# A quantised feed-forward stage rewritten: prelude by quarters, squares and scaling on ScalarE, pairs of tiles overlapped, clip and subtraction in one pass

**Profile.** How to read it: one execution, slowest core, us unless ns; L and a number is a source line. 1 busy time by engine, 2 the same in 40 slices (tenths; PEclk the granted TensorE clock), 3 DMA queues, 4 the chain that set the end, 5 groups by cost and what they waited for, 6 DMA issues and landing times. The chain is left out here.

```text
span 1701.4 us, 28320 instructions
## 1 busy us (share of the span) xinstructions
PE 1338.8 (79%) x8134; PEld 1035.4 (61%) x8134; DVE 1149.0 (68%) x2491; ACT 842.1 (49%) x1961; POOL 852.8 (50%) x983
## 2 busy tenths in 40 slices
PE   5999999556882799999999999545787774526994
PEld 4888888454661699999999998311232222224663
DVE  5777774654336576676767766679999986974444
ACT  4777775522321466666666766474554541311221
POOL 4555553323664566665656665413667662033552
PEclk9999999767996799999999999866999996557997
DMA  3222221420112100000000000100000002020113
GB/s 84 64 68 63 64 67 33 105 75 25 45 40 77 35 22 19 19 21 17 21 17 17 21 18 1 33 0 1 0 1 0 0 0 99 1 75 22 37 39 89
DMA packets 91971, 61.07 MB, mean 36 GB/s; under 512 B 13554, under 2 KB 86135, under 8 KB 91888
## 3 DMA queue, kind: packets, MB, share of 16 engines
q1 hardware_dynamic: 86320, 50.60, 10.8%
q0 software_dynamic: 4992, 9.32, 2.1%
q10 hardware_dynamic: 576, 0.13, 0.0%
HBM read 43.19 MB, written 17.73 MB: 36 GB/s over the span
## 5 line engine op out<-in xcount | busy, mean ns | idle before, releaser
L633 POOL TENSOR_TENSOR x_probs<-x_probs,x_recip_den 128x578 f32<-128x578 f32 (+1 forms) x192 | 213.6, 1112 | 227.7 <-DVE x_recip_den L541 227.7
L1748 POOL TENSOR_TENSOR ss_states_c<-ss_states,ss_c_rows 128x1024 f32<-128x1024 f32 x64 | 151.3, 2365 | 94.6 <-DVE ss_states L1716 86.3
L1666 PE MATMUL ss_y_ps<-ss_states_c,all_ident 128*128 128x512 f32 x256 | 135.1, 653 | 45.6 <-POOL ss_states_c L1748 36.6
L310 PE MATMUL x_probs_T_ps<-all_ident,x_probs 128*96 128x128 f32 (+2 forms) x1152 | 158.9, 274 | 10.8 <-DVE x_probs_T_lo L560 4.2
L560 DVE TENSOR_TENSOR x_probs_T_lo<-x_probs_T_ps,x_probs_T_hi 97x768 fp32r<-97x768 f32 x128 | 122.4, 956 | 48.7 <-ACT x_probs_T_hi L424 46.1
L424 ACT ACTIVATE x_probs_T_hi<-x_probs_T_ps 97x768 fp32r<-97x768 f32 x128 | 103.8, 811 | 101.7 <-PE x_probs_T_ps L310 101.7
L310 PEld LDWEIGHTS x_probs_T_ps<-all_ident,x_probs 128*96 128x96 f32 (+2 forms) x1152 | 133.9, 136 | 26.0 <-issue 11.8
L1716 DVE TENSOR_TENSOR_SCAN ss_states<-ss_decay,ss_drive 128x1024 f32<-128x1024 f32 x64 | 146.0, 2282 | 0.0
L415 ACT ACTIVATE x_probs<-x_scores,x_neg_max 128x289 f32<-128x289 f32 x256 | 125.6, 499 | 4.5 <-DVE x_neg_max L534 3.2
L323 PE MATMUL x_values_ps<-x_probs_T_hi,x_ctx_rows_hi 96*128 96x256 f32 (+1 forms) x384 | 119.1, 310 | 1.2 <-DVE x_probs_T_lo L560 0.8
L275 PE MATMUL x_keys_T_ps<-all_QT,all_M 128*128 (+1 forms) x768 | 108.8, 287 | 13.0 <-PEq L735 6.6
(11 more groups left out here) (433 smaller groups left out, 3590.2 us busy)
## 6 DMA issues: line engine op xcount, KB each, us to landing
x_ctx_rows<-in_ctx SPq DMA_DIRECT2D x64, 96.0 KB
kv_a<-x_normed_rows SPq DMA_DIRECT2D x64, 96.0 KB
x_ctx_rows<-kv_a SPq DMA_DIRECT2D x64, 96.0 KB
moe1w_w_in_T<-in_moe_w_in_T SPq DMA_DIRECT2D x8, 512.0 KB, 6.9
x_ctx_rows<-in_ctx SPq DMA_DIRECT2D x64, 32.5 KB
kv_b<-x_normed_rows SPq DMA_DIRECT2D x64, 32.5 KB
x_ctx_rows<-kv_b SPq DMA_DIRECT2D x64, 32.5 KB
moe0w_w_in_T<-in_moe_w_in_T SPq DMA_DIRECT2D x8, 256.0 KB, 4.4
```

The costliest lines, as they stand in the source:

```text
L310: last = pe.transpose(Tp[0:rows[c], o // 512, o % 512:o % 512 + P], Pr[:, par(j), r, cols[c]:cols[c] + rows[c]], w["ident"][:])
L633: pool.tensor_tensor(Pr[:, par(j)], Pr[:, par(j)], RD[:, par(j), :].rearrange("p (r o) -> p r o", o=1).to_broadcast([P, 2, KEYS]), ALU.mul ...
L1666: last = pe.matmul(Yp[:, h, :], w["ident"][:], HC[:, i % 2, h, :], start=(n == 0), stop=(n == NS - 1))
L1748: pool.tensor_tensor(HC[:, i % 2], H[:, i % 2], both(cs[:, i % 2, :]), ALU.mult).then_inc(s_hc, 1)
```

**Starting point.**

| what | value |
|---|---|
| three executions | 1704.49 / 1710.11 / 1711.82 us |
| the profiled execution's own time; its span | 1703.17 us; 1701.4 us |
| busy over the span: PE, DVE, ACT, POOL | 1338.8, 1149.0, 842.1, 852.8 us |
| this stage: projection and first statistics | 1406.0 to 1417.7 us of the span |
| first norm, scaling, rounding, transposes | 1417.7 to 1436.5 us |
| the eight pairs | 1436.5 to 1487.7 us |
| last statistics, second norm, next block's norm | 1487.7 to 1507.0 us |
| granted TensorE clock in the eight pairs | 0.53 of full speed |

**Computes.**

```python
def rmsnorm(x, w):
    return x * rsqrt(mean(x * x, axis=-1) + 1e-6) * w

def bitlinear(x, w):                       # int8-like activations, ternary weights
    ws = maximum(mean(abs(w)), 1e-5)
    wq = clip(round(w / ws), -1, 1) * ws
    xm = maximum(max(abs(x), axis=-1), 1e-5)
    xq = clip(round(x * (127 / xm)), -128, 127) * (xm / 127)
    return xq @ wq.T

h = rmsnorm(x + mamba_block(x), norm1_w)   # 2048 x 128
gate = sigmoid(bitlinear(h, gate_w))       # 2048 x 512
up = bitlinear(h, up_w)                    # 2048 x 512
f = bitlinear(gate * up, down_w)           # 2048 x 128
out = rmsnorm(h + f, norm2_w)              # x += out, then the last mixture of experts
```

**Patch.** The statistics of both norms become Square activations with an accumulated sum on ACT. The first norm, maximum, scaling and rounding run by quarters, with the scaling as an Identity activation on ACT. In the pairs the scaling also moves to ACT, the clip below at -128 is dropped and the clip above joins the subtraction in one pass, the product's buffers are doubled, and the rounding of pair i-1 and the residual sum of pair i-2 follow the product of pair i. The squares of the second norm go between the pairs on ACT.

```diff
-        stats = sb("out_stats", [P, 2, NT, 6])
-        mv = sb("out_mean_var", [P, 2, NT, 2])
+        sq = sb("squares", [P, TQ, D])
...
-        gu = sb("gate_up", [P, 2, FD])
-        g2 = sb("gate_up_rounded", [P, 2, FD])
+        gu = sb("gate_up", [P, 4, FD])
+        g2 = sb("gate_up_rounded", [P, 4, FD])
...
-            for k, measured, done in ((0, s_ms, s_rs), (1, s_ms2, s_rs2)):
+            for k, done in ((0, s_rs), (1, s_rs2)):
                 for q in range(Q):
-
                     c = slice(q * TQ, (q + 1) * TQ)
-                    pool.wait_ge(measured, q + 1)
-                    link(pool.tensor_tensor(ms[:, k, c], mv[:, k, c, 0], mv[:, k, c, 0], ALU.mult))
-                    link(pool.tensor_tensor(ms[:, k, c], ms[:, k, c], mv[:, k, c, 1], ALU.add))
+                    pool.wait_ge(s_ms, k * Q + q + 1)
                     link(pool.tensor_tensor(ms[:, k, c], ms[:, k, c], eps[:], ALU.add))
                     pool.tensor_tensor(rs[:, k, c], ms[:, k, c], w["minus_half"][:, 0:TQ],
                                        ALU.pow).then_inc(done, 1)
...
-            pe.wait_ge(s_q, 1)
-            for k in range(2):
-                for i in range(8):
-                    t = 8 * k + i
-                    last = pe.transpose(tb[:, k, i * P:(i + 1) * P], qb[:, t, :], idb[:])
+
+            def tokens_T(q):
+                pe.wait_ge(s_q, q + 1)
+                wait(pe, s_qT, q - 1)
+                for i in range(TQ):
+                    last = pe.transpose(tb[:, q % 2, i * P:(i + 1) * P], qb[:, q * TQ + i, :], idb[:])
                 last.then_inc(s_tm, 1)
...
+            def gate_up(i):
+                for t in (2 * i, 2 * i + 1):
+                    pe.wait_ge(s_qT, t // TQ + 1)
+                    wait(pe, s_gate, t)
+                    pe.matmul(gp[:], qT[:, t * P:(t + 1) * P], wq[:, 0, :], start=True, stop=True).then_inc(s_gm, 1)
+                    wait(pe, s_gu, t - 1)
+                    pe.matmul(up[t % 2][:], qT[:, t * P:(t + 1) * P], wq[:, 1, :], start=True,
+                              stop=True).then_inc(s_um, 1)
+
+            def down(i):
+                pe.wait_ge(s_gq, i + 1)
+                if i == 0:
+                    pe.wait_ge(s_qT, Q)
+                for t in (2 * i, 2 * i + 1):
...
+            for q in range(Q):
+                tokens_T(q)
+            gate_up(0)
+            for i in range(NP):
+                if i + 1 < NP:
+                    gate_up(i + 1)
+                if i >= 1:
+                    down(i - 1)
+            down(NP - 1)
...
+            def squares(k, q):
+                if k == 0:
+                    act.wait_ge(s_yout, q + 1)
+                else:
+                    act.wait_ge(s_dout, TQ * (q + 1))
+                wait(act, s_ms, k * Q + q)
+                for i in range(TQ):
+                    t = q * TQ + i
+                    last = act.activation(sq[:, i, :], R[:, t, :], ACT.Square, scale=float(D) ** -0.5,
+                                          accum_out=ms[:, k, t:t + 1])
+                last.then_inc(s_ms, 1)
+
+            def scaled(q):
+                act.wait_ge(s_am, q + 1)
+                for t in range(q * TQ, q * TQ + TQ):
+                    last = act.activation(qa[:, t, :], Hn[:, t, :], ACT.Identity, scale=ar[:, 0, t:t + 1],
+                                          bias=rnd[:, 0:1])
+                last.then_inc(s_qa, 1)
+
+            def tokens_T(q):
+                act.wait_ge(s_tm, q + 1)
+                act.activation(qT[:, q * NQ:(q + 1) * NQ], tb[:, q % 2, 0:NQ], ACT.Copy).then_inc(s_qT, 1)
+
+            def gates(i):
+                for t in (2 * i, 2 * i + 1):
+                    act.wait_ge(s_gm, t + 1)
+                    wait(act, s_gu, t - 1)
+                    act.activation(gate[:, t % 2, :], gp[:], ACT.Sigmoid, scale=sc[:, 0, t:t + 1]).then_inc(s_gate, 1)
+
+            def second_scaled(i):
+                act.wait_ge(s_gam, i + 1)
+                wait(act, s_gq, i - 1)
+                for t in (2 * i, 2 * i + 1):
+                    last = act.activation(g2[:, t % 4, :], gu[:, t % 4, :], ACT.Identity, scale=ar[:, 1, t:t + 1],
+                                          bias=rnd[:, 0:1])
+                last.then_inc(s_ga, 1)
+
+            def second_T(i):
+                for t in (2 * i, 2 * i + 1):
                     act.wait_ge(s_gtm, t + 1)
                     wait(act, s_dm, t - 1)
                     act.activation(gT[:, t % 2].rearrange("p c t -> p (c t)"), tb[:, t % 2, 0:FD],
                                    ACT.Copy).then_inc(s_gT, 1)
 
+            act.wait_ge(s_po, 1)
+            for q in range(Q):
+                squares(0, q)
+            for q in range(Q):
+                scaled(q)
+                if q >= 1:
+                    tokens_T(q - 1)
+            tokens_T(Q - 1)
+            gates(0)
+            for i in range(NP + 1):
+                if i + 1 < NP:
+                    gates(i + 1)
+                if i < NP:
+                    second_scaled(i)
+                if i >= 1:
+                    second_T(i - 1)
+                if i >= 4 and i % 2 == 0:
+                    squares(1, i // 2 - 2)
+            squares(1, Q - 1)
+
...
-            def rounded(dst, src, width):
-
-                lo, hi = width
-                link(dve.tensor_scalar(src, src, ROUND + lo, ROUND + hi, ALU.max, ALU.min))
-                return dve.tensor_scalar(dst, src, ROUND, None, ALU.subtract)
-
-            def measure(k, q, sem):
-
-                for t in range(q * TQ, q * TQ + TQ):
-                    last = dve.bn_stats(stats[:, k, t, :], R[:, t, :])
-                link(last)
-                for t in range(q * TQ, q * TQ + TQ):
-                    last = dve.bn_aggr(mv[:, k, t, :], stats[:, k, t, :])
-                last.then_inc(sem, 1)
+            def whole(dst, src):
+
+                return dve.tensor_scalar(dst, src, ROUND + 127.0, ROUND, ALU.min, ALU.subtract)
+
+            def reciprocal(k, c):
+
+                link(dve.tensor_scalar(am[:, k, c], am[:, k, c], 1e-5, None, ALU.max))
+                link(dve.reciprocal(ar[:, k, c], am[:, k, c]))
+                return dve.tensor_scalar(ar[:, k, c], ar[:, k, c], 127.0, None, ALU.mult)
...
-                dve.wait_ge(s_yout, q + 1)
-                measure(0, q, s_ms)
-            for t in range(NT):
...
-                last = dve.tensor_scalar(qa[:, t, :], Hn[:, t, :], ar[:, 0, t:t + 1], ROUND, ALU.mult, ALU.add)
-            link(last)
-            for k in range(2):
-                link(dve.tensor_scalar(sc[:, k, :], am[:, 0, :], wscale[:, k:k + 1], 1.0 / 127, ALU.mult, ALU.mult))
-            rounded(qb[:], qa[:], (-128.0, 127.0)).then_inc(s_q, 1)
...
+            def first_whole(q):
+                a, b = q * TQ, q * TQ + TQ
+                dve.wait_ge(s_qa, q + 1)
+                whole(qb[:, a:b, :], qa[:, a:b, :]).then_inc(s_q, 1)
+
+            for q in range(Q):
+                a, b = q * TQ, q * TQ + TQ
+                dve.wait_ge(s_rs, q + 1)
+                for t in range(a, b):
+                    last = dve.scalar_tensor_tensor(out=Hn[:, t, :], in0=R[:, t, :], scalar=rs[:, 0, t:t + 1],
+                                                    in1=w["norm1_row"][:], op0=ALU.mult, op1=ALU.mult)
+                link(last)
+                link(dve.tensor_reduce(am[:, 0, a:b], Hn[:, a:b, :], AX.X, ALU.max, apply_absolute_value=True))
+                reciprocal(0, slice(a, b)).then_inc(s_am, 1)
+                for k in range(2):
+                    dve.tensor_scalar(sc[:, k, a:b], am[:, 0, a:b], wscale[:, k:k + 1], 1.0 / 127, ALU.mult, ALU.mult)
+                if q >= 1:
+                    first_whole(q - 1)
+            first_whole(Q - 1)
+
+            def second(i):
+                t0 = 2 * i
+                wait(dve, s_ga, i - 1)
+                for t in (t0, t0 + 1):
                     dve.wait_ge(s_gate, t + 1)
                     dve.wait_ge(s_um, t + 1)
-                    dve.scalar_tensor_tensor(out=gu[:, t % 2, :], in0=up[t % 2][:], scalar=sc[:, 1, t:t + 1],
+                    dve.scalar_tensor_tensor(out=gu[:, t % 4, :], in0=up[t % 2][:], scalar=sc[:, 1, t:t + 1],
                                              in1=gate[:, t % 2, :], op0=ALU.mult, op1=ALU.mult).then_inc(s_gu, 1)
...
+                link(dve.tensor_reduce(am[:, 1, c], gu[:, t0 % 4:t0 % 4 + 2, :], AX.X, ALU.max,
+                                       apply_absolute_value=True))
+                reciprocal(1, c).then_inc(s_gam, 1)
+                dve.tensor_scalar(sc[:, 2, c], am[:, 1, c], wscale[:, 2:3], 1.0 / 127, ALU.mult, ALU.mult)
+
+            def second_whole(i):
+                t0 = 2 * i
+                dve.wait_ge(s_ga, i + 1)
                 wait(dve, s_gtm, t0)
-                rounded(gb[:], g2[:], (-128.0, 127.0)).then_inc(s_gq, 1)
-
-            def third(t):
-
-                dve.wait_ge(s_dm, t + 1)
```

(114 more changed lines are left out.)

**Outcome.** New time over old: 0.9908, so faster.

The changed kernel took 1692.1 us (median of 7 runs, 1685.83 to 1697.75), the kernel before 1706.67 us beside it (7 runs, 1703.3 to 1711.82). The ratio is 0.9908, with a 95% interval of 0.9888 to 0.9927: 0.9% faster, 12 to 19 us. The forecast was 1698.5 us, with a range of 1692 to 1706: the time came out at its lower edge.

What follows compares the result with a forecast made beforehand. VectorE bound the pairs before; afterwards a loop of waits through ScalarE and TensorE would hold rounds at 5.4 us. Gains of 2 (prelude), 5 (pairs) and 4.7 us (tail), together 11.7, gave 1698.5 us, range 1692 to 1706.

Steps and rivals of the forecast that it cites:

- the first two terms: Prelude and pairs in the forecast's sum: 2 us earlier in the prelude, 5 us less over the eight pairs.
- 5 us in the pairs: Eight pairs, from first product to last residual: 46 us instead of 51.2.
- the ring: Pairs: Sigmoid, wait, Sigmoid, scalings, copies and wait for the next gate product, through ACT and PE, hold each round at 5.4 us.
- The extra stage of the pipeline: Pairs: the added pipeline stage gives back part of the 0.7 us a pair, leaving a 5 us gain.
- 2 us in the prelude: Prelude: transposes and the copy behind the last rounding shrink to a quarter, so it ends 2 us earlier.
- The priced part: Prelude: transposes and the copy behind the last rounding shrink to a quarter, 2 us.
- Its term for the scalings: Pairs: the two scalings moved to ACT take about 1.1 us a round, taken like the two copies.
- 4.7 us of statistics behind the pairs: Tail: the last statistics leave DVE, 3.5 us, and with their aggregates 4.7 us in all.
- A granted clock in the pairs of 0.53, which should stay: Pairs: PE's granted clock was expected to stay at 0.53.
- The reloads of the activation table: Pairs, strongest way to slower: Square or Identity can't share Sigmoid's table; two loads a pair at 1.28 us, some 20 us.

**Why the prediction was wrong: the gains in the pairs and the prelude were priced too low.**

The main cause of the measured gain is work taken off VectorE where nothing else was the limit. The stage became 14.4 us shorter (102.93 to 88.50 us), which is the whole gain within the interval of 12 to 19 us. Its parts are 3.1 us in the prelude (up to the first product of gate and up), 6.5 in the eight pairs of tiles and 4.8 behind them. The forecast of 11.7 us put them at 2, 5 and 4.7. The steps of the forecast that failed are the first two terms.

- **5 us in the pairs: too small, 6.5 measured.** This is the largest miss among the terms of the sum. The forecast let a ring, a loop of waits through ScalarE and TensorE, hold each of the rounds at 5.4 us. It doesn't bind in the first: they took 3.30, 3.90 and 4.78 us, and in the first two VectorE was the limit, without a gap and with less to do. With a second buffer for the gate product, which shortens the ring, these two stayed at 3.31 and 3.90 us; with the clip in two passes on VectorE the second took 4.63. The seven rounds together took 34.1 us instead of 42.0. The extra stage of the pipeline gave back 1.3 us between the last maximum and the last residual (8.4 instead of 7.0 us). 7.9 less 1.3 is the 6.5 measured. The forecast's own terms don't even reach 5: seven rounds that are each 0.7 us shorter give 4.9, less what the extra stage gives back.
- **2 us in the prelude: too small, 3.1 measured.** The priced part, the transposes and the copy behind the last rounding, came close: VectorE's wait there shrank from 5.17 to 3.39 us, and the first norm, scaling and rounding ahead of it from 13.6 to 13.2. Left out was that VectorE no longer takes the first statistics ahead of that norm, which then began 0.9 us earlier (10.29 instead of 11.20 us into the stage). That 0.9 is held down by TensorE's projection: it was busy 9.64 us in the changed kernel's profile, at a granted clock of 0.77, and 9.01 before. In three variants with the same code there it was busy 9.01 us too, and the norm began at 9.66 us, 1.5 earlier than before the change.
- **The ring through ScalarE and TensorE: right for the late rounds.** The forecast said that a pair would not fall to VectorE's own 4.5 us but stop at about 5.4, held by Sigmoid, wait, Sigmoid, scalings, copies and a wait for the next gate product. The late rounds took 5.64. With the second buffer for the gate product the pairs fell by another 4.8 us, an estimated 1.6 of them at most by a granted clock of 0.67 instead of 0.58; with the scaling back on VectorE the late rounds became shorter, 5.35 us, although VectorE had more to do. Its term for the scalings was low: 1.1 us taken from the copies, 1.51 measured.
- **Where the gain of the pairs comes from: not said.** The forecast priced the two passes off VectorE together and let the ring cap them. The pairs took 51.20 us before and 44.66 with the whole change. With only the joined clip and subtraction they took 45.43; with the moved scaling and the overlap, but the clip in two passes, 45.76. So either part alone brings most of the 6.5 us, 5.8 or 5.4, and the second adds only 0.8 or 1.1: once one is in, the late rounds are down to 5.35 or 5.65 us, and the second part doesn't shorten them: with both they take 5.64. The gain can't be split into shares. The moved scaling and the overlap need each other, as they were built here: with the scaling on ScalarE and no overlap the pairs took 57.91 us, 6.7 more than before; with overlap and the scaling on VectorE 46.52, 1.1 more than without either. In the first of these the scalings also queued behind the next pair's Sigmoids, for up to 1.3 us a round, so the 57.91 us hold for that order alone.
- **4.7 us of statistics behind the pairs: right.** 4.8 us measured, though the row that the forecast names carries only 3.5 of its 4.7 us. With the statistics put back on VectorE 4.75 us lay there again. The pairs then became 0.74 us shorter, all of it behind the last maximum: the squares delay the last pair's scalings and don't lengthen the ring.
- **A granted clock in the pairs of 0.53, which should stay: 0.58 measured.** For a short time it was all of full speed, and one late round took 5.23 instead of 5.64 us. So 0.4 of the 6.5 us is luck.
- **The reloads of the activation table: did not come.** One load in the stage, as before.
- **The total.** The forecast of 1698.5 us lies 6.4 us above the measured 1692.1. Of these 3.4 come from the time before: 1710.11 us over three runs, which the forecast started from, and 1706.67 over seven. The rest is the gain, 11.7 us forecast and 14.4 in the stage, where prelude and pairs together were 2.6 us short.

The Trainium skill, "ScalarE: Activation LUTs", section "What ACT_TABLE_LOAD costs", says that each operand that is a column of one value per partition adds about 93 ns to an activation. The trace agrees roughly: an Identity of 512 columns with a column as scale and one as bias took 802 ns, the Copy without either 584 to 595, so two such operands went with 207 to 218 ns. An estimate by that page would have put the scalings at 0.78 us each, and the ring at 5.8 us, with the two overlapping by 0.1 us as the copies do.

Not settled: what each part of the prelude (quarters, scaling on ScalarE, joined clip) is worth by itself, as no run took them apart; and what the moved scaling is worth without overlap if it goes ahead of the next pair's Sigmoids.

**What to carry to other kernels.**

Moving work from a full engine to an idler one helps only up to the next loop of waits, and it lengthens that loop if the work lands inside it; add up the loop before counting the move, and look at the first and the last rounds by themselves, as other limits hold there. Parts of a change don't add: the joined pass was worth 5.8 us put first and 1.1 put last, the moved scaling with the overlap 5.4 put first and 0.8 put last. So ask of each part what limits the version that it is added to. The late rounds took 5.35 us with the joined pass alone and 5.64 with the whole change, whose lead of 0.8 us is made in the first rounds. Over many more pairs the simpler kernel would be ahead, by 0.3 us a pair; that is an estimate from these rounds, and no run has more pairs.

**What the runs showed of the hardware.**

- A Square activation of 128 values with an accumulated sum shows as two instructions, 0.30 and 0.19 us, and a tile of the kind started every 0.29 us.
- TensorE's granted clock in the changed kernel's pairs was 0.58 of full speed over the stretch, and for a short time all of it. In that time the wait for the next gate product was 0.70 instead of 1.13 us, and that round took 5.23 us among others of 5.64. The kernel before had such a time too (0.99 from 1458 to 1460 us), and its rounds stayed at 6.07 us, as VectorE was their limit. The changed kernel's stretches ahead of the full clock, with it and behind it:

```profile
1451.70:1457.30 5.60, 3.14 (x19) 1.77 (x20) 4.43 (x11) 3.71 (x7) 0.00 (x0) 0.63 0.00 0
1457.30:1459.10 1.80, 1.06 (x10) 0.56 (x10) 1.70 (x6) 1.09 (x4) 0.00 (x0) 1.00 0.01 5
1459.10:1463.50 4.40, 2.36 (x15) 1.41 (x14) 3.65 (x7) 3.63 (x7) 0.00 (x0) 0.52 0.02 4
```

- The code ahead of the stage, the same in all eight profiled kernels, took 1404.8 to 1413.8 us. That spread of 9 us is larger than most differences asked about here, and a stage timed from its own start is free of it.
